# Three VectorE instructions added to the reciprocal of the softmax sums in an eight-core transformer kernel

### What is the reference?

```python
def _L0_attn_ref(x, ...):
    ...
    scores = jnp.einsum('bqhd,bkhd->bhqk', Q, K) / math.sqrt(D_K)
    causal = jnp.tril(jnp.ones((Sx, Sx), dtype=bool))
    scores = jnp.where(causal, scores, -jnp.inf)
    attn = jax.nn.softmax(scores, axis=-1)
    out = jnp.einsum('bhqk,bkhd->bqhd', attn, V).reshape(Bx, Sx, N_HEADS * D_K)
    return out @ W_o
...
x = x + _L0_attn_ref(_layernorm(x, axis=-1), ...)
x = x + _L0_ffn_ref(_layernorm(x, axis=-1), ...)      # 8 experts, gated
x = x + _L1_attn_ref(_layernorm(x, axis=-1), ...)     # full attention, same form
x = x + _L1_ffn_ref(_layernorm(x, axis=-1), ...)      # 64 of 128 groups attend
```

### What does the change do?

The exponential now writes its row as float32 into a scratch tile (`s32`) and no longer as bf16 into `rows`. Three DVE instructions follow, each over 1x1024 elements: Z times this row, 2 minus the product, and that times the row, which is one Newton step for the reciprocal. The last one writes the bf16 row that TensorE broadcasts.

```diff
             em.op("scalar",
-                  lambda e: e.activation(B.rows.ap()[64:65, 0:1024],
+                  lambda e: e.activation(B.s32.ap()[64:65, 0:1024],
                                          ev[64:65, 0:1024], AF.Exp,
                                          bias=0.0, scale=-1.0),
-                  inc=f"{p}_recip", waits=(f"{p}_lnz",))
+                  inc=f"{p}_r0", waits=(f"{p}_lnz",))
+            em.op("vector",
+                  lambda e: e.tensor_tensor(
+                      ev[64:65, 0:1024], B.psum_t.ap()[64:65, 2048:3072],
+                      B.s32.ap()[64:65, 0:1024], ALU.mult),
+                  inc=f"{p}_nu", waits=(f"{p}_r0",))
+            em.op("vector",
+                  lambda e: e.tensor_scalar(
+                      ev[64:65, 0:1024], ev[64:65, 0:1024], 2.0, -1.0,
+                      ALU.subtract, ALU.mult),
+                  inc=f"{p}_ng", waits=(f"{p}_nu",))
+            def _r1(e):
+                with em.nc.allow_low_precision(reason="bf16 recipZ bcast"):
+                    return e.tensor_tensor(
+                        B.rows.ap()[64:65, 0:1024], ev[64:65, 0:1024],
+                        B.s32.ap()[64:65, 0:1024], ALU.mult)
+            em.op("vector", _r1, inc=f"{p}_recip", waits=(f"{p}_ng",))
             wbc = [f"{p}_recip",
                    f"{tag}a{qb}w{4 if (n_hp == 8 and hp >= 4) else 0}_negcrd"]
             em.op("tensor",
```

### What does the profiler show before the change?

One profiled execution on the slowest core, in us unless ns is written; L12 is line 12 of the kernel. 1 busy time (PEld: TensorE's weight loads), 2 busy tenths in 40 slices (PEclk: granted clock), 3 DMA queues, 4 the chain that ended last, 5 costly groups with the idle time before them and its releaser, 6 DMA issues. The chain is left out here.

```text
span 7608.4 us, 58786 instructions; the slowest of 8 cores (7566.9 to 7608.4 us)
## 1 busy us (share of the span) xinstructions
PE 4620.4 (61%) x19542; PEld 1601.5 (21%) x19720; DVE 2537.9 (33%) x4994; ACT 2300.5 (30%) x2656; POOL 68.3 (1%) x110
## 2 busy tenths in 40 slices
PE   3456663599366767664334556636984667776633
PEld 1011112243231123111110111122432211231101
DVE  4532226444621112113445322264455211221134
ACT  0245560000025442652102455600000354435621
POOL 0000000000000000000000000000000000000000
PEclk8667776799668776886566677767986677768765
DMA  2000000220100000002030000001201000100021
GB/s 68 6 0 0 1 0 1 34 45 12 17 12 0 0 14 3 1 0 44 22 92 6 0 0 1 1 1 34 45 12 17 12 0 0 16 2 0 0 44 50
DMA packets 66643, 116.96 MB, mean 15 GB/s; under 512 B 15258, under 2 KB 21660, under 8 KB 66352
## 3 DMA queue, kind: packets, MB, share of 16 engines
q0 software_dynamic: 42656, 77.21, 6.1%
q1 hardware_dynamic: 23696, 35.98, 1.4%
HBM read 173.60 MB, written 16.78 MB: 25 GB/s over the span
## 5 line engine op out<-in xcount | busy, mean ns | idle before, releaser
L721 ACT ACTIVATE pool<-ps,ev 128x1024 bf16<-128x1024 f32 x1408 | 1516.2, 1112 | 422.8 <-PE ps L702 406.9
L674 PE MATMUL ps<-pool 128*65 128x512 bf16 x3328 | 1190.4, 444 | 564.6 <-ACT pool L721 237.5
L1192 PE MATMUL ps<-pool 128*128 128x512 bf16 x4014 | 884.5, 380 | 40.7 <-DMA pool<-L_ffn_expert_w 36.5
L702 PE MATMUL ps<-pool 64*128 64x512 bf16 x3328 | 751.1, 463 | 0.0
L622 DVE TENSOR_TENSOR pool<-ps,ev 64x512 bf16<-64x512 f32 x128 | 87.4, 683 | 1948.2 <-ACT ev L618 1948.2
L1204 DVE SCALAR_TENSOR_TENSOR xres<-ps,s,xres 128x512 f32<-128x512 f32 x512 | 384.3, 751 | 539.6 <-PE ps L1192 539.6
L316 PE MATMUL ps<-id_bf,sbf 128*128 128x128 bf16 x1024 | 126.5, 301 | 635.7 <-DVE sbf L282 429.1
L1192 PEld LDWEIGHTS ps<-pool 128*128 128x128 bf16 x4096 | 401.9, 98 | 522.8 <-issue 43.0
L674 PEld LDWEIGHTS ps<-pool 128*65 128x65 bf16 x3328 | 256.0, 118 | 1136.4 <-issue 1136.4
L254 ACT ACT_TABLE_LOAD x8 | 10.3, 1283 | 1438.1 <-DVE stats L247 1438.1
L779 PE MATMUL ps<-pool 128*128 128x512 bf16 x992 | 313.8, 475 | 36.8 <-DVE pool L642 34.8
(11 more groups left out here) (269 smaller groups left out, 4232.7 us busy)
## 6 DMA issues: line engine op xcount, KB each, us to landing
pool<-L_ffn_expert_w POOLq DMA_DIRECT2D x16, 2048.0 KB, 15.0
xres<-x SPq DMA_DIRECT2D x2, 8192.0 KB, 35.5
out<-xres SPq DMA_DIRECT2D x2, 8192.0 KB, 25.7
pool<-L_attn_W_qkv POOLq DMA_DIRECT2D x48, 256.0 KB, 3.6
pool<-L_attn_W_o POOLq DMA_DIRECT2D x4, 1024.0 KB, 8.7
pool<-L_attn_W_out POOLq DMA_DIRECT2D x16, 256.0 KB, 3.5
pool<-L_ffn_Wq POOLq DMA_DIRECT2D x2, 2048.0 KB, 16.3
pool<-L_ffn_Wk POOLq DMA_DIRECT2D x2, 2048.0 KB, 26.0
```

What stands on the lines that cost most here:

```text
L674: slot=slot, first=first, last=last: e.matmul(B.bank(cbnk, p0=0, p1=65), v_slice(hp, kt, head), B.pl("attn", slot * 512, 512), start=first ...
L702: pp1=pp1, bnk=bnk: e.matmul(B.bank(bnk), kt_slice(hp, kt, head), B.pl("qt", (hp % 4) * 512, 512, p0=pp0, p1=pp1), start=True, stop=True, ...
L721: lambda e, bA=bA: e.activation(B.pl("attn", bA * 512, 1024), B.psum_t.ap()[:, bA * 512:(bA + 2) * 512], AF.Exp, bias=fm_col(ev, negcol), ...
L1192: lambda e, e_=e_, tt=tt, nh=nh, c=c, bnk=bnk: e.matmul(B.bank(bnk), B.pl("xnt", c * 2048 + tt * 128, 128), B.pl("ew", (e_ % 2) * 8192 + c ...
```

### What were the times without the change?

| what | value |
|---|---|
| time, median of 2 runs | 7720.36 us (7716.34 to 7724.39) |
| the profiled execution's own time | 7610.0 us |
| its span on the slowest core | 7608.4 us |
| TensorE busy (matmul) | 4620.4 us, 61% of the span |
| DVE busy | 2537.9 us, 33% |
| ACT busy | 2300.5 us, 30% |
| mean granted TensorE clock, slowest core | 0.736 |

### What was expected?

The prediction took the serial softmax-reciprocal chain between heads as the bound: three added DVE instructions and handovers, 3.6 us times 128, about 460 us, plus 0 to 60 us for the clock, giving 8185 us, range 8120 to 8250 us.

### What happened to the run time?

The edit cost 6.6% of the run time.

| what | before | after |
|---|---|---|
| time, median of all runs (us) | 7721.78 (7606.28 to 7821.61, 10 runs) | 8153.14 (8069.43 to 8334.97, 13 runs) |
| ratio, with its 95% interval | | 1.066 [1.0575, 1.0746] |
| span of the profiled execution, slowest core (us) | 7608.4 | 8067.9 |
| mean granted TensorE clock of that core | 0.736 | 0.724 |
| TensorE busy (matmul) (us) | 4620.4 | 4661.3 |

The change made the kernel slower.

What follows compares the result with a forecast made beforehand.

Steps and rivals of the forecast that it cites:

- idle DVE time would hide nothing: Between exponential and broadcast: DVE, idle 6.26 us before its multiply, starts the added instructions at once, but everybody else waits.
- TensorE has no work of the next head to do meanwhile: Between two heads: the next head's scores stand behind the broadcast in TensorE's order, so nothing overlaps the serial chain.
- the strongest way to another outcome: Added instructions run beside TensorE and ACT work of neighbouring heads; time stays near 7720 us; within 2% given 0.02.
- The size of the steps: Between exponential and broadcast: three DVE instructions 3.26 us, plus handover and gaps, 3.6 us, 128 times, about 460 us.
- The clock: At the broadcast, already at 1.2 GHz: TensorE's longer idle stretch adds 0 to 60 us for epilogues that kept 2.4 GHz.
- The absolute time: Whole kernel: 8185 us, range 8120 to 8250 us; slower by over 2% given 0.97.

### Why was the prediction right?

**The main cause** is the length of a chain on which everybody waits. The three added VectorE instructions stand between ACT's exponential and TensorE's broadcast of the reciprocals, each waiting for the one before, while TensorE and ACT have nothing else to do. TensorE's wait for the row went from 311.1 to 748.7 us, 3.42 us more in each of the 128 epilogues (one for each block of queries and pair of heads, in two layers and two sequences); ACT's wait behind it grew by 452.1 us, and the span of the profiled execution by 459.5 us. With the same three instructions executed where nobody waits for them, the kernel took 7610.79 us in its fastest run against 7592.22 us of the kernel before, and 7719.41 us against 7776.46 us in the medians; with the chain doubled, TensorE's wait grew by another 441.0 us.

**That idle DVE time would hide nothing** was right. DVE stood still for 1948 us in front of its multiply and had room for the 398 us. But the room was there because DVE waited in this chain too, and a step put into the chain moves the others back by its whole length.

**That TensorE has no work of the next head to do meanwhile** was right. The next scores stand behind the broadcast in TensorE's order, and the strongest way to another outcome, that the steps would overlap with such work and the time stay near 7720 us, did not happen: the way from the end of the exponential to the broadcast grew from 0.17 to 3.59 us in the mean of 128, and the 3.59 us are just the three instructions (1.22 + 0.68 + 1.22 us) and the four handovers around them (0.10 + 0.11 + 0.11 + 0.15 us). In a quarter of the epilogues no scores stand behind the broadcast, since they end a group of heads; there too TensorE had nothing to do before it.

**The size of the steps** was somewhat too large. The forecast summed two products at 1.225 us, one subtract-and-multiply at 0.805 us, 0.17 us from ACT to DVE and two gaps of 0.10 us: 3.6 us, 460 us in all; the handover to TensorE it left as it was, at 0.25 us. The products took 1.22 us, as forecast. The subtract-and-multiply took 0.684 us, which is the largest error, 0.12 us in each epilogue. The row it was priced from, over 128x1024, read its two scalars from a tile, per partition, while the added one has constants and one partition; a cast over 128x1024 without scalars took 0.694 us, which points to the scalars, but no run isolates them. ACT to DVE took 0.10 us, and the two gaps 0.11 us each. The handover to TensorE took 0.15 us. It had been 0.25 us in only 32 of the 128 epilogues, one of which the forecast had read, and 0.14 us in the others, so it changed as little as forecast. This brings 3.6 us down to the 3.42 us of the mean: 438 us instead of 460 us. The Trainium skill bears on one of these: "VectorE: DVE Perf Modes", section "Mode 2×_2P — use both read ports for one tensor", says that a float32 instruction with one tensor in SBUF and a constant can take two elements per cycle, and one with two tensors only one. The trace agrees: between 8 and 1024 columns the products went from 0.164 to 1.222 us, 1.04 ns per column, and the subtract-and-multiply from 0.163 to 0.684 us, 0.51 ns per column.

**The clock** was allowed 0 to 60 us, and the real part is inside. In the kernel before some broadcasts still ran at 2.4 GHz (the fastest 371 ns, the median 600 ns; 34 of 128 took under 450 ns); after the change none did (598 ns at least). Losing it is worth the 14.5 us by which ACT's wait grew more than TensorE's. Filling TensorE's standstill with 12 matmuls whose result nobody reads raised the granted clock from 0.724 to 0.759 and gave back only 30.5 us of the span, since the row of reciprocals came no earlier. So an overpriced chain (22 us too much) and the clock (14.5 us, and about 7 us of the span elsewhere, which were not traced further) nearly cancel. That 460 us came so close to the 459.5 us between the profiled executions is luck in this part: the mechanism and its size were right to 5%, not to 0.1%.

**The absolute time** of 8185 us lay 32 us above the measured median of 8153.14 us and inside 8120 to 8250 us. It rests on its base too: the forecast added 465 us to 7720.36 us, the median of two executions, which the later median of 7721.78 us confirmed. Added to the 7608.4 us of the profiled execution, the same 465 us give 8073 us, against 8067.9 us measured. The medians differ by 431 us and the profiled executions by 459.5 us, and the ratio of 1.066, applied to 7608.4 us, gives 502 us, with an interval of 1.0575 to 1.0746 (437 to 568 us). The executions after the change that this ratio rests on spread from 8069.43 to 8153.14 us; the shortest on either side differ by 463 us. The rows determine the increase more closely than the times do.

### What carries over to other kernels?

Before asking whether an engine has room for added work, ask who waits for its result. Where one instruction's output gates the next work of TensorE and ACT, each further step costs its full duration plus a handover, times the number of repetitions, here 3.4 us times 128; the same steps cost nothing that could be measured for certain when they stood beside the chain (18.6 us between the shortest executions, against 463 us). In such a chain a short step isn't free either: of the 437.6 us of added wait, 100 us stayed when the three instructions worked on 8 columns in place of 1024.

### What did the runs show of the hardware?

- A row on one partition costs as much as a full tile: a product over 1x1024 took 1.217 to 1.222 us, and over 128x1024 1.225 us. So the added work saved nothing by being a single row.
- A dependent DVE instruction of 8 columns took 0.158 to 0.164 us, and with the gap of 0.11 us in front of it (13.5 / 128) about 0.27 us. Three of them in the chain lengthened TensorE's wait by 0.78 us, 0.26 us each.
- The longer TensorE waited, the fewer broadcasts behind the wait ran at 2.4 GHz: 34 of 128 after 2.4 us, 9 after 3.2 us, none after 5.8 or 9.3 us (counted as those under 450 ns). With 12 matmuls put into the wait it was 80 of 128. The length of the wait doesn't decide alone: in the kernel before it had the same mean, 2.43 us, ahead of the short and of the long broadcasts, and all 34 short ones lay in the second layer's attention.
- The broadcast's duration tells which level it got: around one of 0.37 us, at 2243.53 us in the kernel before, the granted clock was 0.96, and around one of 0.60 us, at 928.22 us, it was 0.50.
